# An attention stage with full-row score matmuls and 16-bit transposes throughout, in a two-layer cross-attention and FFN kernel

## The chip, the cores and the metric

The kernel runs on one core of one Trainium2 chip. The metric is the device time of one execution in microseconds (us). A profiled execution gives, beside its time, a span from the first to the last instruction and a record of every instruction and transfer.

## What is computed

The reference is four residual steps on x, 1024 tokens of width 256 (four sequences of 256), in float32. Each step works on a layer norm of x.

```
x = x + L0_xattn(layernorm(x), tokens, ctx, ctx, ctx)     # 4 experts picked by token id, silu(gate) * up, down
x = x + L0_ffn(layernorm(x), gate_cp, up_cp, down_cp)     # dense FFN 256 -> 1024 -> 256, weights from spline points
x = x + L1_xattn(layernorm(x), ctx, Wq, bq, Wkv, bkv, Wp, bp)
x = x + L1_ffn(layernorm(x), ...)                          # shared FFN + 16 routed experts, 8 of 16 used
```

The change is in the third step:

```
q = fq_sym((x @ Wq + bq) * 0.25)        # 16 heads of width 16, rounded to 8-bit steps per row
k, v = fq_sym(k), fq_sym(v)             # from ctx @ Wkv + bkv; v is rounded per column
attn = softmax(q @ k^T)                 # 1024 x 1024 for each of 16 heads
attn = round(attn / s) * s, with s = max(attn) / 255       # per row, 0 to 255
out = attn @ v;  return out @ Wp + bp
```

## The kernel before

The program is written engine by engine (`sync`, `gpsimd`, `scalar`, `vector`, `tensor` blocks), and the engines meet by counting semaphores alone. The order of the work up to the attention scores is one list, `ORDER`, which each engine walks: norm, expert and spline work of L0, keys and values, norm 1, sixteen `gu`/`y` pairs of the dense FFN, norm 2, and the queries. SyncE issues every transfer, in program order, on one queue.

- **Keys and queries as operands.** Rounded values are exact in bf16, and K is split into three bf16 parts of 16 columns, so a head fills 48 of the 64 columns that it has in the tile `wide`; the fourth part is zero for keys. Eight DMA transposes (one for each 128 tokens) turn `wide` into `kT`, in which two heads share the 128 partitions: rows 0 to 47 and 64 to 111 are used. Queries go the same way, through `wide` again, into `qT`.
- **The attention stage** has 128 steps (`STEPS`), g = 8 * head + token tile. In step g, TensorE writes the scores of 128 queries against 1024 keys into one of three PSUM slots (two matmuls of 512 columns, 48 rows), VectorE takes the row maximum, GpSimd (VectorE for g < 8) makes the bias from it (`offset`), and ScalarE takes the exponential into `pu`, scaled so that the row's largest count is 255. TensorE may score step g once the exponential of g - 3 is done.
- **Turning the counts.** Two steps make a pair, and each pair is transposed by DMA into `pT`. Pairs 0 and 2 of every four (`BYTES`) are packed: the counts of both steps lie as bytes in 1024 16-bit words, the transpose goes to `word`, and GpSimd spreads the bytes into `pT` in two casts (`unpack`), six steps behind. Pairs 1 and 3 hold 16-bit counts and are transposed as 2048 columns. `pu` has three buffers, `pT` four.
- **Mixing.** `mix(g - LAG)` multiplies a step's turned counts (eight matmuls with 128 rows and 16 moving columns) with the rounded values. It stands on TensorE's queue right behind the scores of g, so it runs ten steps late (`LAG`).
- **Loads for the last two stages.** Wq, Wp and the weights of the routed FFN have tiles of their own in the region `C`, and all their loads stand on SyncE's queue behind the second residual sum. ScalarE makes their high parts and GpSimd the low parts (`low`) ahead of the attention steps.

## Time and profile before

| | before |
|---|---|
| time, median of 3 runs | 511.88 us (510.87 to 513.03) |
| time of the profiled execution | 512.31 us |
| its span | 510.5 us |
| busy: TensorE / VectorE / ScalarE / GpSimd | 416.1 / 400.5 / 318.5 / 241.1 us |
| first score matmul to last transposed pair | 218.46 to 404.6 us |

The busy times are of the whole span, and no engine is full over all of it. What a change is worth is read in its own stage: there, in the profile's timeline and its chain of work, one sees which engine or transfer each instruction waited for. The granted clock of TensorE is a share of 2.4 GHz; in this kernel it is 1.00 or 0.50 (1.2 GHz), and a mean over a window that holds both lies between.

### The profile page before, as it was taken

The page shows a single profiled execution, that of the slowest core. Times are in us where ns is not written, and L with a number is a line of the kernel's source. Part 1 is how long each engine was busy: PE and PEld are TensorE (multiplying, and loading weights), DVE is VectorE, ACT ScalarE, POOL GpSimd, SP SyncE. Part 2 cuts the span into 40 slices and gives each one's busy share as a digit, 9 for nine tenths or more (in the row PEclk, how much of TensorE's full clock was granted, in tenths as well). Part 3 has the DMA queues.
Part 4 walks back from the last instruction along what each step waited for, and adds up shares of the span by engine and source line. Part 5 has one row for each costly group of instructions (what it writes and reads, how often), then busy time and mean ns, then how long its engine had stood idle before and what let it go on. Part 6 is the DMA issues. An engine that isn't in the chain of part 4 may idle for free.

```text
span 510.5 us, 7374 instructions
## 1 busy us (share of the span) xinstructions
PE 416.1 (82%) x2556; PEld 257.0 (50%) x2556; DVE 400.5 (78%) x555; ACT 318.5 (62%) x523; POOL 241.1 (47%) x270
## 2 busy tenths in 40 slices
PE   1677889597999947069999999999999669899985
PEld 1566778586878837012222323322222458566664
DVE  5799998638683377979988989999898376599994
ACT  3545552551222236069988989999888734799971
POOL 1756652402530004814555555655555730299980
PEclk9989999977999998555555555555555577999998
DMA  8711000000008019778788867778886600244432
GB/s 291 310 35 49 1 1 1 0 0 2 0 1 157 9 44 214 138 147 138 137 142 150 135 134 151 145 138 141 150 135 134 104 0 2 88 165 150 143 121 82
DMA packets 130693, 52.15 MB, mean 102 GB/s; under 512 B 119120, under 2 KB 127184, under 8 KB 130016
## 3 DMA queue, kind: packets, MB, share of 16 engines
q1 hardware_dynamic: 130656, 51.68, 46.0%
q8 instruction: 20, 0.33, 0.3%
q14 instruction: 17, 0.14, 0.1%
HBM read 21.19 MB, written 1.11 MB: 44 GB/s over the span
## 4 chain that ended last, share of the span: by engine, by line
PE 27%; DVE 26%; DMA 15%; POOL 13%; ACT 11%; issue 7%; SPq 0%; ACTq 0%; DVEq 0%; POOLq 0%
DVE smax L1035 8%; DMA pT<-pu 7%; ACT pu L722 6%; PE psum L1144 6%; DMA wb<-router_rows 6%; PE psum L1145 6%; PE psum L1299 5%; PE psum L1146 5%; POOL hp L588 5%; POOL pT L382 5%; DVE pl L805 3%; PE psum L1164 3%; DVE prod L845 3%; POOL smax L371 3%; ACT ph L596 2%
## 5 line engine op out<-in xcount | busy, mean ns | idle before, releaser
L722 ACT ACTIVATE pu<-psum,smax,qs 128x1024 uint16<-128x1024 f32 (+1 forms) x128 | 153.7, 1203 | 33.4 <-DVE smax L371 16.2
L1035 DVE TENSOR_REDUCE smax<-psum 128x1 f32<-128x1024 f32 x128 | 156.7, 1224 | 19.8 <-PE psum L1299 15.5
L1299 PE MATMUL psum<-kT,qT 48*128 48x512 bf16 x256 | 131.6, 617 | 30.6 <-DMA qT<-wide 17.0
L1284 PEld LDWEIGHTS psum<-vint,pT 128*128 128x128 f16 x1024 | 37.2, 106 | 103.6 <-issue 98.7
L382 POOL CAST pT<-word 128x1024 uint16<-128x1024 uint8 x64 | 66.3, 1037 | 17.4 <-DMA word<-pu 13.7
L588 POOL TENSOR_TENSOR hp<-hp,wb 128x512 f32<-128x512 f32 x32 | 50.8, 1611 | 33.9 <-DMA wb<-router_rows 33.5
L371 POOL TENSOR_SCALAR smax<-smax,nqs 128x1 f32<-128x1 f32 x120 | 32.1, 267 | 73.3 <-DVE smax L1035 69.5
L1284 PE MATMUL psum<-vint,pT 128*128 128x16 bf16 x1024 | 48.4, 177 | 4.4 <-POOL pT L382 3.6
L805 DVE TENSOR_TENSOR pl<-prod,ph 128x512 fp32r<-128x512 f32 x32 | 38.9, 1216 | 15.1 <-ACT ph L596 15.1
L596 ACT ACTIVATE ph<-prod 128x512 fp32r<-128x512 f32 x32 | 20.2, 632 | 40.6 <-DVE prod L845 39.8
L845 DVE TENSOR_TENSOR prod<-gate_s,psum 128x512 f32<-128x512 f32 x34 | 23.1, 679 | 27.8 <-PE psum L1146 15.7
L1299 PEld LDWEIGHTS psum<-kT,qT 48*128 48x128 bf16 x256 | 16.6, 107 | 46.4 <-ACT pu L722 24.8
L1164 PE MATMUL psum<-idf,xn 128*128 128x128 f32 x64 | 14.9, 425 | 28.4 <-DVE xn L823 26.8
L805 DVE TENSOR_TENSOR el<-hp,eh 128x512 fp32r<-128x512 f32 x32 | 32.8, 1025 | 4.2 <-ACT eh L596 0.6
L639 ACT ACTIVATE gate_s<-psum 128x512 f32<-128x512 f32 x34 | 20.2, 595 | 23.3 <-PE psum L1146 23.2
L515 POOL TENSOR_TENSOR gate_s<-gate_s,mask 128x512 f32<-128x512 f32 x16 | 19.9, 1248 | 26.8 <-ACT gate_s L639 26.8
L1164 PEld LDWEIGHTS psum<-idf,xn 128*128 128x128 f32 x64 | 13.0, 226 | 29.6 <-DVE xn L823 17.7
L1369 PE MATMUL psum<-xlh,e 128*128 128x512 f32 x64 | 25.4, 397 | 0.5 <-DVE prod L845 0.5
L1144 PE MATMUL psum<-hh,w3h 128*128 128x512 f32 x64 | 25.8, 403 | 0.0
L1145 PE MATMUL psum<-hl,w3h 128*128 128x512 f32 x64 | 25.7, 401 | 0.0
L1146 PE MATMUL psum<-hh,w3l 128*128 128x512 f32 x64 | 25.6, 400 | 0.0
L1370 PE MATMUL psum<-xll,e 128*128 128x512 f32 x64 | 25.3, 396 | 0.0
(201 smaller groups left out, 911.8 us busy)
## 6 DMA issues: line engine op xcount, KB each, us to landing
wb<-router_rows SPq DMA_DIRECT2D x16, 512.0 KB, 3.6
cps<-in_cpw SPq DMA_DIRECT2D x3, 1024.0 KB, 12.4
X<-in_x SPq DMA_DIRECT2D x2, 512.0 KB, 4.0
craw<-in_ctx_t SPq DMA_DIRECT2D x1, 1024.0 KB, 7.8
tab<-in_table SPq DMA_DIRECT2D x1, 1024.0 KB, 10.4
side<-in_upper SPq DMA_DIRECT2D x1, 1024.0 KB, 14.4
e1raw<-in_rwg_t SPq DMA_DIRECT2D x2, 512.0 KB, 10.6
e1raw<-in_rw_t SPq DMA_DIRECT2D x2, 512.0 KB, 9.7
```

What stands on the lines that cost most here:

```text
L371: eng.tensor_scalar(smax[g % 4][:, 1:2], smax[g % 4][:, 0:1], nqs[:, t, h:h + 1], LOG255, ALU.mult, ALU.add).then_inc(S["maxed"], 1)
L382: eng.tensor_copy(o, w.bitcast(U8).rearrange("p (k a) -> p a k", a=2)[:, g % 2, :]).then_inc(S["unpacked"], 1)
L588: pool.tensor_tensor(hp[u], hp[u], half(wb[e % 2][:, :], k % 2), ALU.mult).then_inc(S["scaled"], 1)
L722: act.activation(counts(g), slot(g), ACT.Exp, bias=smax[g % 4][:, 1:2], scale=qs[:, t, h:h + 1], accum_out=zsum[h % 3][:, t:t + 1]).then_i ...
L805: dve.tensor_tensor(o, plain(a), plain(b), ALU.subtract).then_inc(S[name], k)
L1035: dve.reduce_max(smax[g % 4][:, 0:1], slot(g), AX.X).then_inc(S["reduced"], 1)
L1144: pe.matmul(o, lhs[0], rhs[0], start=start, stop=False, skip_group_check=not group)
L1145: pe.matmul(o, lhs[0], rhs[1], start=False, stop=False, skip_group_check=not group)
L1146: return pe.matmul(o, lhs[1], rhs[0], start=False, stop=stop, skip_group_check=not group)
L1164: mm = pe.transpose(bank[n % RING][:, t * P:(t + 1) * P], src[:, 4 * h + t, k * P:(k + 1) * P], idf[:, :])
L1284: mm = pe.matmul(mixed[h % 2][:, t * HD:(t + 1) * HD], p[:, c * P:(c + 1) * P], vint[:, c, h * HD:(h + 1) * HD], start=c == 0, stop=c == N ...
L1299: mm = pe.matmul(slot(g)[:, b * HALF:(b + 1) * HALF], qT[rows, h // 2, t * P:(t + 1) * P], kT[rows, h // 2, b * HALF:(b + 1) * HALF], star ...
```

## The change

Four things are done together.

1. The score matmuls take all 128 rows. `kT` becomes two tiles: `kT[0]` has the even head of each pair of heads and zeros in rows 64 to 127, `kT[1]` zeros in rows 0 to 63 and the odd head. `qT` is read whole, so that the other head's query rows meet zeros. GpSimd makes the two tiles: a memset of half of `kT[1]`, a copy of the transposed odd heads, a memset of half of `kT[0]`.
2. No pair is packed (`BYTES = ()`): all 64 transposes carry 2048 16-bit columns, and the 64 casts of GpSimd go.
3. `LAG` is 8 in place of 10.
4. The second key tile takes the space of other tiles. Wq and its bias are loaded earlier, ahead of the key transposes. The raw weights of the later stages lie in the region `R`, over the normalised input `xn`, and so their loads wait until the last transposed block of norm 2 has been read. GpSimd's bias addition and its `low` steps wait until both halves of the rounded queries are ready (`q_ready` 2).

```diff
-BYTES = (0, 2)
-LAG = 10
+BYTES = ()
+LAG = 8
...
-        kT = place("B", "kT", [P, HEADS // 2, T], BF16)
+        kT = [place("B", "kT0", [P, HEADS // 2, T], BF16), place("O", "kT1", [P, HEADS // 2, T], BF16)]
...
             sp.wait_ge(S["kv_plain"], 8)
+            load(wqraw[:, :, :], wq.rearrange("(k p) n -> p k n", p=P), "wq_in")
+            load(bqb[:, :], row(bq, D), "wq_in")
             sp.wait_ge(S["k_ready"], 3)
             for t in range(NT):
-                sp.dma_start_transpose(kT[:, :, t * P:(t + 1) * P],
+                sp.dma_start_transpose(kT[0][:, :, t * P:(t + 1) * P],
                                        wide[:, t, :, :].rearrange("p h w -> p (h w)")).then_inc(S["k_turned"], 16)
 
             sp.wait_ge(S["residual"], 2)
-            load(wqraw[:, :, :], wq.rearrange("(k p) n -> p k n", p=P), "wq_in")
-            load(bqb[:, :], row(bq, D), "wq_in")
+            sp.wait_ge(S["drained"], drained(FIRST[("norm", 2, 3)]))
             load(wpraw[:, :, :], wp.rearrange("(k p) n -> p k n", p=P), "moe_in")
...
-            pool.wait_ge(S["residual"], 2)
             pool.wait_ge(S["k_ready"], 3)
+            pool.wait_ge(S["v_round"], 2)
+            pool.memset(kT[1][0:SLOT, :, :], 0.0).then_inc(S["k_split"], 1)
+            pool.wait_ge(S["k_turned"], 16 * NT)
+            pool.wait_ge(S["k_split"], 1)
+            pool.tensor_copy(kT[1][SLOT:P, :, :], kT[0][SLOT:P, :, :]).then_inc(S["k_split"], 1)
+            pool.wait_ge(S["k_split"], 2)
+            pool.memset(kT[0][SLOT:P, :, :], 0.0).then_inc(S["k_split"], 1)
+            pool.wait_ge(S["k_split"], 3)
             pool.wait_ge(S["wq_high"], 1)
...
-
+            pool.wait_ge(S["q_ready"], 2)
             pool.wait_ge(S["norm_ready"], 12)
...
-            pe.wait_ge(S["k_turned"], 16 * NT)
+            pe.wait_ge(S["k_split"], 3)
...
-                rows = slice(SLOT * (h % 2), SLOT * (h % 2) + 3 * HD)
...
-                    mm = pe.matmul(slot(g)[:, b * HALF:(b + 1) * HALF], qT[rows, h // 2, t * P:(t + 1) * P],
-                                   kT[rows, h // 2, b * HALF:(b + 1) * HALF], start=True, stop=True)
+                    mm = pe.matmul(slot(g)[:, b * HALF:(b + 1) * HALF], qT[:, h // 2, t * P:(t + 1) * P],
+                                   kT[h % 2][:, h // 2, b * HALF:(b + 1) * HALF], start=True, stop=True)
```

GpSimd's queue between the key rounding and the attention steps, before (`wide` and `kraw` hold the keys; `wql` is the low part of Wq):

```order
L536 TENSOR_TENSOR kraw<-kraw,wide 128x2048 x2
L542 TENSOR_TENSOR wql<-wqraw,wqh 128x512
L548 TENSOR_TENSOR X<-X,bpb 128x2048
L553 TENSOR_TENSOR wpl<-wpraw,wph 128x512
L553 TENSOR_TENSOR swl<-swraw,swh 128x512
```

The same place of the queue in the changed kernel (`kT_111` is `kT[0]`, `kT_112` is `kT[1]`):

```order
L541 TENSOR_TENSOR kraw<-kraw,wide 128x2048 x2
L546 MEMSET kT_112 64x8192
L549 COPY kT_112<-kT_111 64x8192
L551 MEMSET kT_111 64x8192
L554 TENSOR_TENSOR wql<-wqraw,wqh 128x512
L560 TENSOR_TENSOR X<-X,bpb 128x2048
L565 TENSOR_TENSOR wpl<-wpraw,wph 128x512
```

Three operations of 8192 elements in each of 64 partitions now stand between the keys and the low part of Wq.

SyncE's queue from the last key transposes to the first pairs of counts, before, with what a row waits for in brackets (`e1raw` are the routed experts' first weights, four loads of 512 KB, of which two stand here):

```order
L405 DMA wqraw<-in_wq 128x2x256 [waits residual]
L405 DMA bqb<-in_bq 128x256
L405 DMA wpraw<-in_wp 128x2x256
L405 DMA bpb<-in_bp 128x256
...
L405 DMA e1raw<-in_rwg_t 64x16x128
L405 DMA e1raw<-in_rw_t 64x16x128
L453 DMA_TRANSPOSE qT<-wide 128x8x128 [waits q_ready] x8
L463 DMA_TRANSPOSE word_125<-pu_117 128x8x128 [waits exped]
L468 DMA_TRANSPOSE pT_121<-pu_118 128x16x128 [waits exped]
```

The same place in the changed kernel (the loads of Wq and its bias now stand ahead of the key transposes):

```order
L409 DMA wpraw<-in_wp 128x2x256 [waits drained,residual]
L409 DMA bpb<-in_bp 128x256
...
L409 DMA e1raw<-in_rwg_t 64x16x128
L409 DMA e1raw<-in_rw_t 64x16x128
L458 DMA_TRANSPOSE qT<-wide 128x8x128 [waits q_ready] x8
L473 DMA_TRANSPOSE pT_125<-pu_122 128x16x128 [waits exped]
L473 DMA_TRANSPOSE pT_126<-pu_123 128x16x128 [waits exped]
```

The sixteen loads still stand ahead of the query transposes. What is new is the wait on `drained` at their head, and that every pair of counts goes as 128x16x128.

## Rows read from the trace of the kernel before

**Rows 1.** The page's head: the span.

```profile
span 510.5 us, 7374 instructions
```

**Rows 2.** Windows, attention: stretch, us, busy of PE, PEld, DVE, ACT, POOL, clock, DMA, GB/s.

```profile
300.00:400.00 100.00, 92.79 (x724) 30.02 (x722) 89.34 (x99) 90.57 (x143) 56.21 (x107) 0.50 0.80 141
```

**Rows 3.** Chain that ended last, attention: start us, us, what.

```profile
277.31 1.30 ACT pu L722 x2
...
282.87 1.30 ACT pu L722 x2
...
284.22 1.04 PE psum L1299 x2
...
285.29 1.24 DVE smax L1035
...
286.94 1.04 POOL pT L382
...
288.23 5.98 DMA pT<-pu
```

**Rows 4.** Timeline, two exponentials on ScalarE and a run of maxima on VectorE.

```profile
271.54 1.21 ACT L722 ACTIVATE pu<-psum,smax,qs 128x1024 uint8<-128x1024 f32 x1 [0.22 <-POOL smax L371]
...
272.74 1.20 ACT L722 ACTIVATE pu<-psum,smax,qs 128x1024 uint8<-128x1024 f32 x1
```

```profile
230.55 3.76 DVE L1035 TENSOR_REDUCE smax<-psum 128x1 f32<-128x1024 f32 x3
```

**Rows 5.** Tile pT: issues (ns min/median/max), landing; window over one 16-bit transpose.

```profile
L468 SPq DMA_TRANSPOSE pT<-pu x32: 1749/1912/3078, 226.5 to 400.4; - x32
...
DMA to landing us min/median/max: 4.2/4.5/6.1
```

```profile
289.50:292.00 2.50, 2.33 (x16) 0.56 (x13) 2.40 (x4) 2.40 (x5) 1.29 (x2) 0.50 1.11 211
```

**Rows 6.** Windows outside attention, columns as in rows 2.

```profile
46.00:48.00 2.00, 0.97 (x4) 0.86 (x5) 1.74 (x3) 1.64 (x4) 1.26 (x2) 1.00 0.00 0
...
428.00:430.00 2.00, 2.00 (x9) 1.63 (x9) 1.22 (x9) 0.31 (x1) 0.00 (x0) 0.56 0.00 0
```

**Rows 7.** GpSimd, VectorE, TensorE and SyncE around the dense FFN; the cast of attention by line.

```profile
98.56 1.80 POOL L529 MEMSET wide<- 128x2048 bf16 x1
...
146.28 4.12 POOL L536 TENSOR_TENSOR kraw<-kraw,wide 128x2048 f32<-128x2048 f32 x1 [5.15 <-DVE wide L910]
```

```profile
L382 POOL CAST pT<-word 128x1024 uint16<-128x1024 uint8 x64 | 66.3, 1037 | 17.4 <-DMA word<-pu 13.7
```

```profile
147.70 3.25 DVE L805 TENSOR_TENSOR pl<-prod,ph 128x512 fp32r<-128x512 f32 x1 [0.70 <-ACT ph L596]
...
169.37 0.69 DVE L805 TENSOR_TENSOR pl<-prod,ph 128x512 fp32r<-128x512 f32 x1 [0.70 <-ACT ph L596]
```

```profile
171.76 0.28 PE L1144 MATMUL psum<-dnh,ph 128*128 128x256 f32 x1
```

```profile
L430 SPq DMA_TRANSPOSE kT<-wide x8: 1318/1336/1341, 154.2 to 163.8; - x8
...
DMA to landing us min/median/max: 3.3/3.4/3.4
```

**Rows 8.** VectorE, SyncE and TensorE around the late loads; a window behind the loads.

```profile
196.04 0.69 DVE L805 TENSOR_TENSOR hl<-psum,hh 128x512 fp32r<-128x512 f32 x1 [0.16 <-ACT hh L596]
```

```profile
188.63 0.43 SPq L405 DMA_DIRECT2D wpraw<-in_wp  x1
...
201.39 2.41 SPq L405 DMA_DIRECT2D e1raw<-in_rw_t  x1
210.95 10.91 SPq L453 DMA_TRANSPOSE qT<-wide  x8
```

```profile
208.00:212.00 4.00, 0.00 (x0) 0.00 (x0) 3.93 (x4) 0.00 (x0) 4.00 (x4) 0.50 0.07 16
```

```profile
218.46 2.71 PE L1299 MATMUL psum<-kT,qT 48*128 48x512 bf16 x6 [16.97 <-DMA qT<-wide]
```

More of the change, by code:

```diff
@@ L174, in build @@
         X = place("", "X", [P, NT, D], FP32)
+        at["R"] = at[""]
         xn = place("", "xn", [P, NT, D], FP32)
@@ L222, in build @@
         dst = [place("A", f"dst{n}", [P, HALF], FP32R) for n in range(2)]
+        at["O"] = at["K"]
         kraw = place("K", "kraw", [P, NT, D], FP32)
@@ L230, in build @@
         at["B"] = base
-        kT = place("B", "kT", [P, HEADS // 2, T], BF16)
+        kT = [place("B", "kT0", [P, HEADS // 2, T], BF16), place("O", "kT1", [P, HEADS // 2, T], BF16)]
+        wqraw = place("B", "wqraw", [P, NK, D], FP32)
+        wqh = place("B", "wqh", [P, NK, D], FP32R)
+        wql = place("B", "wql", [P, NK, D], FP32R)
+        bqb = place("B", "bqb", [P, D], FP32)
         at["P"] = at["B"]
@@ L249, in build @@
         at["C"] = base + 54 * 1024
-        wqraw = place("C", "wqraw", [P, NK, D], FP32)
-        wqh = place("C", "wqh", [P, NK, D], FP32R)
-        wql = place("C", "wql", [P, NK, D], FP32R)
-        wpraw = place("C", "wpraw", [P, NK, D], FP32)
+        wpraw = place("R", "wpraw", [P, NK, D], FP32)
+        swraw = place("R", "swraw", [P, NK, 2, HID], FP32)
+        s2raw = place("R", "s2raw", [P, D], FP32)
+        wgraw = place("R", "wgraw", [P, NK, NE], FP32)
+        wdraw = place("R", "wdraw", [P, NK, 2 * LAT], FP32)
+        wuraw = place("R", "wuraw", [P, D], FP32)
+        assert at["R"] <= at["H"]
+        e1 = place("C", "e1", [P, NE, 2, HID], FP32R)
+        e1raw = place("C", "e1raw", [P, NE, 2, HID], FP32)
+        assert at["C"] <= at["O"] - NT * D * 8
+        at["C"] = at["O"]
         wph = place("C", "wph", [P, NK, D], FP32R)
         wpl = place("C", "wpl", [P, NK, D], FP32R)
-        bqb = place("C", "bqb", [P, D], FP32)
         bpb = place("C", "bpb", [P, D], FP32)
-        swraw = place("C", "swraw", [P, NK, 2, HID], FP32)
         swh = place("C", "swh", [P, NK, 2, HID], FP32R)
         swl = place("C", "swl", [P, NK, 2, HID], FP32R)
-        s2raw = place("C", "s2raw", [P, D], FP32)
         s2h = place("C", "s2h", [P, D], FP32R)
         s2l = place("C", "s2l", [P, D], FP32R)
-        wgraw = place("C", "wgraw", [P, NK, NE], FP32)
         wgs = place("C", "wgs", [P, NK, 2, NE], FP32R)
         wgh, wgl = wgs[:, :, 0, :], wgs[:, :, 1, :]
-        wdraw = place("C", "wdraw", [P, NK, 2 * LAT], FP32)
         wdh = place("C", "wdh", [P, NK, 2 * LAT], FP32R)
         wdl = place("C", "wdl", [P, NK, 2 * LAT], FP32R)
-        wuraw = place("C", "wuraw", [P, D], FP32)
         wuh = place("C", "wuh", [P, D], FP32R)
@@ L273, in build @@
         biasb = place("C", "biasb", [P, NE], FP32)
-        e1 = place("C", "e1", [P, NE, 2, HID], FP32R)
         e2 = place("C", "e2", [P, NE, 2, LAT], FP32R)
-        e1raw = place("C", "e1raw", [P, NE, 2, HID], FP32)
-        e2raw = place("C", "e2raw", [P, NE, LAT], FP32)
+        e2raw = place("G", "e2raw", [P, NE, LAT], FP32)
         at["D"] = base
@@ L315, in build @@
             "kv_plain", "k_biased", "k_scales", "k_steps", "k_ready", "v_round", "wkv_high", "wkv_low",
-            "wq_high", "wq_low", "bp_added", "q_ready", "k_turned", "q_turned0", "q_turned1",
+            "wq_high", "wq_low", "bp_added", "q_ready", "k_turned", "k_split", "q_turned0", "q_turned1",
             "scored", "reduced", "maxed", "exped", "landed0", "landed1", "landed2", "unpacked", "mix_done", "head_out",
```

## The prediction

> **What bounds the kernel now.** I read the page's head and the windows first, then the chain of work that ended last, then the timeline of each engine around the places that the change touches. The span is 510.5 us [rows 1]; the profiled execution took 512.31 us, so 1.8 us lie around the span, and it stands 0.4 us above the median of the runs shown (511.88). All sums below are made against 512.31.
>
> The attention stage is where most of the change lies. It runs from the first scores at 218.46 [rows 8] to the issue of the last pair of counts at 400.4 [rows 5], 181.9 us for 128 steps. No engine is full there: TensorE is busy 93% and ScalarE 91% of the window, VectorE 89%, the DMA engines 80% [rows 2]. What sets the pace is a loop. The chain comes back to ScalarE's exponentials after 282.87 - 277.31 = 5.56 us, and goes through the scores (1.04), the maximum (1.24) and a cast of GpSimd (1.04) [rows 3]: the bias of a step stands behind a cast on GpSimd's queue. The loop takes 5.56 us for four steps, 1.39 a step, and 128 of those are 177.9 us. The other 4.0 us are the filling of the pipeline at both ends and some waits for late transposes.
>
> TensorE's clock is 0.50 there, 1.2 GHz, from end to end [rows 2]. A matmul of 512 columns takes 427 ns at this clock and 213 at 2.4 GHz, so the pair of score matmuls has 0.43 us to give back, if the clock rises.
>
> **The attention loop after the change.** Without the cast, the loop goes from a step to the one three later, since there are three PSUM slots: exponential with its handover 1.30, scores 1.04, maximum 1.24 [rows 3], one bias, and the handovers. The 5.56 us less these three and the cast leave 0.94 us for two biases and seven handovers; with one bias and fewer handovers I take 0.52. At 1.2 GHz that is 4.10 / 3 = 1.37 us a step; at 2.4 GHz it is 3.67 / 3 = 1.22. Then three others stand at nearly the same place. ScalarE can start an exponential 1.20 us after the last (272.74 - 271.54), and VectorE's maxima come three in 3.76 us, 1.25 each [rows 4], with small work at each head's end. A 16-bit transpose moves its 0.52 MB in 2.50 us (211 GB/s over that window) [rows 5], and with every pair 16-bit that is 1.25 a step. I take 1.27 a step with the clock up: 162.6 us, plus the 4.0 for the ends.
>
> The transposes have little air in this. `pu` has three buffers, so ScalarE needs a pair landed two pairs later, 5.1 us at this pace. The usual landing is 4.5 us, but some take up to 6.1 [rows 5]; the chain has one of 5.98 us [rows 3], and four more like it. At the old pace (5.56) such a one cost 0.2 to 0.4 us. Now nearly twice as many transposes are of this kind, and one costs about 0.8: for nine I add 7 us. Attention: 162.6 + 4.0 + 7 = 173.6, so **-8.3 us**. Its bounds: 1.22 a step and no late landing, 160 (-22), and the whole DMA time scaled up, which is a rival below.
>
> **LAG 8** I cost at nothing. The mix of a pair's even step stands behind the scores seven steps after the pair's last exponential begins, of which three are the loop's lead: four steps and a score, 4 x 1.27 + 0.6 = 5.7 us, against a landing of 4.5. If landings took 6.1, TensorE would wait 0.4 us each time. The transpose's own wait on `mix_done` of four pairs back falls two steps earlier and holds nobody. The drain is as before: the last pair was 16-bit already. With full rows the weight loads and columns are the same in number, so at one clock the score matmuls cost the same.
>
> **The key tiles, +3.1 us.** GpSimd's three new operations start at 154.2, when the third key part is written (SyncE's first key transpose) [rows 7]. From a cast of 1024 elements in 1.04 us and a memset of 2048 in 1.80 us [rows 7] I take 0.85 ns an element, 7.0 us each. The memset of `kT[1]` runs to 161.2. The copy waits for the last key transpose, 163.8 + 3.4 = 167.2, and runs to 174.2; the second memset to 181.2, ahead of the last blocks of norm 2 at 196 [rows 8]. They hide behind the FFN's matmuls, but they disturb VectorE. The subtraction `pl` takes 0.69 us alone, and took 3.25 when GpSimd's subtraction of 146.28 to 150.40 ran: it ended at 150.95, just behind GpSimd [rows 7]. The copy will hold the `pl` of 169.37 in the same way until 174.2 + 0.6 = 174.8, where TensorE wanted it at 171.76 [rows 7]: +3.1 us, and all behind it is later by as much. Its bounds: nothing, if the copy falls between two `pl`, and +10.8 if it goes at the pace of that subtraction (4.12 us for 2048, so 16 us for 8192, less the same slack).
>
> For the memsets, if they held VectorE too, each would cost some 2.5 us, +5 together, and that is in the range; no row shows a memset beside this kind of subtraction, and I take 0. The Trainium skill, "SBUF — State Buffer", on the shared port pair, says that a GpSimd instruction and a VectorE one with two SBUF inputs exclude each other only where the GpSimd one reads SBUF. By that rule the copy costs its 3.1 and the memsets nothing; on the subtraction the trace agrees (3.25 against 0.69).
>
> **The late loads, +3.5 us.** The loads of `wpraw` and all behind it were issued from 188.63. They now wait for the last `hl` of norm 2, 196.04 + 0.69 = 196.73 [rows 8]: 8.1 us later. Wq, which went ahead of them, does not matter, since the engines were not full then. The data of the last `e1raw` was in at 208.3 (7% of the window from 208 is used) and will be in at 216.4; SyncE is done issuing it at 203.8 + 8.1 = 211.9 [rows 8]. The query transposes stand behind, on the same queue. They were issued from 210.95, eight in 10.91 us, and the scores began 7.5 us later with the fourth landed [rows 8]. Now the first finds the engines busy until 216.4; four at 1.25 to 1.36 us are 5.0 to 5.4, and with 0.7 for the end the scores begin near 222.0: **+3.5 us**. VectorE will have the rounded queries earlier, since GpSimd no longer works beside it then, but these loads are the later ones. If they were not, the gain would be up to 3 us (-3).
>
> GpSimd's `low` steps now run from `q_ready` 2 on, under the first eight steps, whose bias VectorE makes: 11 us of cover. If it were gone, the overhang would fall on step 8, a few us once.
>
> **Sum.** -8.3 + 3.1 + 3.5 = -1.7, so 510.6 us for the profiled execution, and **510.2** as a median.
>
> **The rivals.**
>
> *The clock stays at 1.2 GHz.* Nothing in this trace shows that rows decide it. What it shows: TensorE half idle and the clock at 1.00 (46 to 48 us), and TensorE full and the clock falling to 1.2 GHz in the window from 428 us, behind router matmuls of 32 columns [rows 6]. So busy time alone is not what decides, and 93% busy with 48 rows stays at 0.50 [rows 2]; that the 48 rows are the reason is a guess, though the likelier one. Then attention is 128 x 1.38 + 4.0 + 3 = 183.6 (+1.7) and the sum 512.3 + 1.7 + 6.6 = 520.6: slower. It decides wherever the clock rises in less than a third of the steps.
>
> The Trainium skill, "TensorE: Matmul & The Clock Gate", part 1, lets the clock follow how busy the array has been and names no rows. By that rule the change leaves the clock as it is and the time is this rival's; on busy time the trace disagrees (0.93 busy, 0.50 granted).
>
> *The DMA engines become the bound.* 80% of 100 us went to 36 pairs, half of them packed [rows 2]: 54 halves, 1.48 us each. At that price 64 pairs take 128 x 1.48 = 190 us, +8 on the stage and 527 in all. Against it: the share counts more than one for a full queue (1.11 in the window over one transpose, which was done in 2.50 us [rows 5]). It decides if a transpose takes over 2.8 us.
>
> *The clock rises and the stage before hides its costs:* `pl` and the copy miss each other, or the query transposes are not held. 512.3 - 8.3 + 0 to 3 = 504 to 507.
>
> **How the numbers follow.** A measurement of this kernel tells about 0.5% from no change (2.6 us). Clock up with the costs as worked out: 0.58, around 510.2, its own range 505 to 516; 0.24 of it faster, 0.27 within, 0.07 slower. Clock stays down: 0.22, slower. DMA bound: 0.08, slower. Costs hidden: 0.12, faster. So faster 0.36, same 0.27, slower 0.37. The range 503 to 521 takes in the likeliest case, the hidden costs and nearly all of the cold clock, and leaves out the DMA bound and tails of both.
>
> **What would show it.** Right: a clock of 1.00 from some steps into attention, no GpSimd in its chain, about 1.3 us a step, one `pl` near 170 us that takes over 5 us, and first scores near 225 (218.5 + 6.6). Wrong: a clock of 0.50 or one that goes up and down; DMA share at 1 with ScalarE waiting on transposes in the chain; or memsets with a long `pl` beside them.

## The result, and the profile after

| | before | after |
|---|---|---|
| time, median (runs of one chip, taken in turn) | 511.38 us (509.72 to 513.03, 4 runs) | 520.71 us (518.40 to 524.18, 4 runs) |
| profiled execution / its span | 512.31 / 510.5 us | 521.81 / 520.0 us |
| first scores to issue of the last pair | 218.46 to 400.35, 181.9 us | 229.43 to 410.9, 181.5 us |

The ratio of after to before is 1.0188, with a 95% interval of 1.0118 to 1.0258. The changed kernel is slower by 9 us, where the forecast was 1.7 us faster. Single executions of some kernels come out 8 to 9 us longer at times; the medians and ranges below have them, the ratios leave them out.

The span tells which parts of it moved.

```profile
span 520.0 us, 7286 instructions
```

It is 9.5 us longer than before [rows 1]. The first scores start 11.0 us later, the attention stage takes 0.4 us less, and what follows it gives back 1.1 us. So next to nothing was gained in attention, and all of the loss lies ahead of it. Of the 11.0 us, 0.7 are there already at the `pl` that the copy holds (it starts at 170.06, before at 169.37), 5.1 come between that `pl` and the end of the last `hl` of norm 2 (32.49 us, 27.36 before), and 5.2 between the last `hl` and the first scores (26.9 us, 21.7 before).

**Ahead of attention, the key tiles.** Next come GpSimd's three new operations, VectorE's `pl` beside them, TensorE behind the held one, and the windows from there on (columns as in rows 2).

```profile
154.63 6.92 POOL L546 MEMSET kT<- 64x8192 bf16 x1 [3.73 <-DVE wide L922]
168.50 7.01 POOL L549 COPY kT<-kT 64x8192 bf16<-64x8192 bf16 x1 [6.95 <-DMA kT<-wide]
175.57 6.92 POOL L551 MEMSET kT<- 64x8192 bf16 x1
```

```profile
157.52 0.69 DVE L817 TENSOR_TENSOR pl<-prod,ph 128x512 fp32r<-128x512 f32 x1 [0.70 <-ACT ph L608]
...
170.06 6.00 DVE L817 TENSOR_TENSOR pl<-prod,ph 128x512 fp32r<-128x512 f32 x1 [0.70 <-ACT ph L608]
...
177.35 0.69 DVE L817 TENSOR_TENSOR pl<-prod,ph 128x512 fp32r<-128x512 f32 x1 [0.70 <-ACT ph L608]
...
183.44 0.69 DVE L817 TENSOR_TENSOR pl<-prod,ph 128x512 fp32r<-128x512 f32 x1 [0.70 <-ACT ph L608]
```

```profile
176.11 0.58 PE L1156 MATMUL psum<-dnh,ph 128*128 128x256 f32 x1 [3.45 <-DVE pl L817]
```

```profile
170.00:174.00 4.00, 2.66 (x12) 1.85 (x10) 3.94 (x1) 0.63 (x2) 4.00 (x1) 1.00 0.00 0
174.00:178.00 4.00, 1.89 (x9) 1.89 (x10) 3.30 (x3) 0.63 (x1) 3.94 (x2) 0.70 0.00 0
178.00:182.00 4.00, 4.00 (x20) 3.50 (x20) 0.04 (x1) 0.60 (x1) 4.00 (x1) 0.87 0.01 2
```

These answer to rows 7. One `pl` took 6.00 us instead of 0.69, and ended just behind the copy; the `pl` beside the first memset and the one beside the second took 0.69. In the kernel before, the `pl` behind that of 169.37 came 4.13 us later and the next 4.13 us after that. Here the steps are 177.35 - 170.06 = 7.29 and 183.44 - 177.35 = 6.09. The first holds the wait on the copy, 3.16 us longer. The second holds something else: TensorE stood still for 3.45 us, its granted clock fell (a mean of 0.70 and 0.87 in the two windows behind, where the kernel before has 1.00), and the next stretch of the FFN, part of it at 1.2 GHz, took 1.96 us more.

**Ahead of attention, the loads.** SyncE's queue between norm 2 and the scores, and the first scores; they answer to rows 8.

```profile
202.64 0.38 SPq L409 DMA_DIRECT2D wpraw<-in_wp  x1
...
213.03 2.80 SPq L409 DMA_DIRECT2D e1raw<-in_rw_t  x1
215.88 11.44 SPq L458 DMA_TRANSPOSE qT<-wide  x4
```

```profile
L458 SPq DMA_TRANSPOSE qT<-wide x8: 1309/1334/5893, 215.9 to 231.5; - x8
```

```profile
229.43 1.87 PE L1310 MATMUL psum<-kT,qT 128*128 128x512 bf16 x4 [21.70 <-DMA qT<-wide]
```

The sixteen loads start 14.0 us later than before. The query transposes behind them are issued from 215.88, and one of them was stuck for 5.89 us behind the loads. TensorE waited for them for 21.70 us.

**Attention.** The windows of the stage.

```profile
225.00:300.00 75.00, 56.95 (x446) 25.23 (x446) 62.40 (x73) 61.18 (x97) 13.54 (x43) 0.58 1.02 186
300.00:400.00 100.00, 76.92 (x712) 38.43 (x713) 88.09 (x100) 88.77 (x145) 19.06 (x72) 0.66 1.09 189
```

GpSimd's share is gone (19 us instead of 56 in the second window), the DMA engines move 189 GB/s instead of 141 [rows 2], and the clock is neither 0.50 nor 1.00: it goes up and down. Five shorter windows show two such turns.

```profile
298.00:302.00 4.00, 2.62 (x31) 1.44 (x30) 4.00 (x5) 3.57 (x6) 0.79 (x3) 0.93 1.29 155
302.00:306.00 4.00, 3.22 (x26) 1.43 (x25) 2.87 (x4) 3.50 (x6) 0.53 (x2) 0.50 1.08 229
...
346.00:350.00 4.00, 2.63 (x39) 1.55 (x37) 3.96 (x7) 4.00 (x7) 0.97 (x4) 0.96 1.14 213
350.00:354.00 4.00, 2.43 (x31) 1.45 (x32) 3.97 (x5) 4.00 (x9) 0.89 (x4) 1.00 1.12 209
...
358.00:362.00 4.00, 3.05 (x29) 1.50 (x26) 2.53 (x4) 3.63 (x7) 0.53 (x2) 0.50 1.05 217
```

The chain of work over one such cycle (start us, us, what) shows both paces and the waits between them.

```profile
296.46 6.02 DMA pT<-pu
302.50 1.30 ACT pu L734 x2
303.85 1.05 PE psum L1310 x2
304.92 1.24 DVE smax L1047
306.24 0.28 POOL smax L375
306.54 1.30 ACT pu L734 x2
...
346.52 2.41 ACT pu L734 x4
348.98 2.37 ACT pu L734 x3
...
351.51 6.23 DMA pT<-pu
357.76 1.30 ACT pu L734 x2
...
368.49 6.32 DMA pT<-pu
```

At 1.2 GHz the loop is exponential, scores, maximum, bias: 306.54 - 302.50 = 4.04 us for three steps, 1.35 a step. With the clock up, ScalarE's exponentials stand back to back, two in 2.41 to 2.46 us. Mostly every 16 to 20 us a pair lands after 5.6 to 6.3 us, and ScalarE waits for it. The list of waits in the stage and the landing times of `pT` say how often.

```profile
ACT pu L734 <- DMA pT<-pu: 8.1, 8, 1.5
```

```profile
L473 SPq DMA_TRANSPOSE pT<-pu x64: 1317/2024/3609, 234.7 to 410.9; - x64
...
DMA to landing us min/median/max: 4.3/4.5/6.3
```

### The profile page after: what moved, and what is told of

It is laid out like the page before. It is cut to its first block, busy times and chain, and to the rows that moved or that the text cites. A ratio compares the mean times of both kernels' runs of the same rounds, so it can differ in the third digit from the quotient of the medians.

```text
span 520.0 us, 7286 instructions
## 1 busy us (share of the span) xinstructions
PE 390.8 (75%) x2556; PEld 272.2 (52%) x2556; DVE 397.5 (76%) x555; ACT 315.7 (61%) x523; POOL 192.0 (37%) x209
## 4 chain that ended last, share of the span: by engine, by line
DVE 27%; PE 23%; DMA 19%; ACT 15%; issue 7%; POOL 6%; SPq 2%; DVEq 0%; ACTq 0%; POOLq 0%
ACT pu L734 11%; DMA pT<-pu 10%; DVE smax L1047 7%; DMA wb<-router_rows 6%; PE psum L1156 5%; POOL hp L600 5%; DVE pl L817 5%; PE psum L1157 5%; PE psum L1310 5%; PE psum L1158 5%; DVE prod L857 3%; PE psum L1176 3%; ACT ph L608 2%; SPq L458 2%; DMA toki<-in_tok 2%
## 5 line engine op out<-in xcount | busy, mean ns | idle before, releaser
L1047 DVE TENSOR_REDUCE smax<-psum 128x1 f32<-128x1024 f32 x128 | 154.3, 1220 | 33.9 <-PE psum L1310 32.9
L734 ACT ACTIVATE pu<-psum,smax,qs 128x1024 uint16<-128x1024 f32 x128 | 153.4, 1201 | 32.7 <-DVE smax L375 14.1
L1310 PE MATMUL psum<-kT,qT 128*128 128x512 bf16 x256 | 117.6, 559 | 57.4 <-ACT pu L734 34.9
L1296 PEld LDWEIGHTS psum<-vint,pT 128*128 128x128 f16 x1024 | 52.5, 110 | 65.7 <-issue 44.2
L817 DVE TENSOR_TENSOR pl<-prod,ph 128x512 fp32r<-128x512 f32 x32 | 45.9, 1436 | 15.1 <-ACT ph L608 15.1
L1310 PEld LDWEIGHTS psum<-kT,qT 128*128 128x128 bf16 x256 | 16.4, 107 | 73.5 <-ACT pu L734 46.1
L1156 PE MATMUL psum<-dnh,ph 128*128 128x256 f32 x64 | 19.3, 301 | 10.7 <-DVE pl L817 10.7
## 6 DMA issues: line engine op xcount, KB each, us to landing
cps<-in_cpw SPq DMA_DIRECT2D x3, 1024.0 KB, 12.8
tab<-in_table SPq DMA_DIRECT2D x1, 1024.0 KB, 10.8
e1raw<-in_rw_t SPq DMA_DIRECT2D x2, 512.0 KB, 10.7
```

Of the source, the lines that this page charges most:

```text
L734: act.activation(counts(g), slot(g), ACT.Exp, bias=smax[g % 4][:, 1:2], scale=qs[:, t, h:h + 1], accum_out=zsum[h % 3][:, t:t + 1]).then_i ...
L817: dve.tensor_tensor(o, plain(a), plain(b), ALU.subtract).then_inc(S[name], k)
L1047: dve.reduce_max(smax[g % 4][:, 0:1], slot(g), AX.X).then_inc(S["reduced"], 1)
L1156: pe.matmul(o, lhs[0], rhs[0], start=start, stop=False, skip_group_check=not group)
L1296: mm = pe.matmul(mixed[h % 2][:, t * HD:(t + 1) * HD], p[:, c * P:(c + 1) * P], vint[:, c, h * HD:(h + 1) * HD], start=c == 0, stop=c == N ...
L1310: mm = pe.matmul(slot(g)[:, b * HALF:(b + 1) * HALF], qT[:, h // 2, t * P:(t + 1) * P], kT[h % 2][:, h // 2, b * HALF:(b + 1) * HALF], sta ...
```

## The experiments

Each ratio is to the kernel before, run on the same chip in the same call. "First scores" is the first weight load for a score matmul (0.03 us ahead of the matmul in the two kernels above; ten of these traces lack the record of the first matmul itself), and "stage" the time from there to the issue of the last pair. Both come from one profiled execution of each kernel; the two profiles of the kernel with one score matmul more differ by 1.2 us in the stage, so a difference of 1 or 2 us in that column is not clear of noise. The changed kernel was not run again beside these: a difference to its 520.71 us is one between medians of different calls, and its own four runs span 5.8 us.

| kernel | median us (range; runs) | ratio (95%) | first scores | stage |
|---|---|---|---|---|
| loads early | 511.81 (510.42 to 515.93; 10) | 1.0007 (0.998 to 1.0034) | 220.3 | 182.3 |
| copy in pieces | 515.07 (513.56 to 519.07; 9) | 1.0057 (1.0025 to 1.0088) | 222.6 | 182.9 |
| 48 rows, all 16-bit | 513.13 (511.56 to 520.89; 10) | 1.0040 (1.0012 to 1.0068) | 220.8 | 183.0 |
| 128 rows, packed | 521.60 (518.56 to 522.72; 4) | 1.0178 (1.0105 to 1.0251) | 227.2 | 180.0 |
| early and pieces | 505.54 (505.24 to 507.20; 4) | 0.9895 (0.9849 to 0.9942) | 214.7 | 180.7 |
| + fourth count buffer | 500.87 (500.19 to 503.52; 4) | 0.9807 (0.9754 to 0.9860) | 213.3 | 174.5 |
| 48 rows, fourth buffer | 507.78 (504.67 to 508.79; 10) | 0.9909 (0.9877 to 0.9940) | 217.4 | 176.9 |
| 48 rows, scores twice | 600.6 (1) | | 217.7 | 272.0 |
| fourth buffer, scores twice | 505.42 (1) | | 214.5 | 178.5 |
| fourth buffer, one score matmul more | 497.91 (1) | | 213.5 | 173.5 |
| the same, timed | 500.99 (499.19 to 502.72; 6) | 0.9812 (0.9787 to 0.9837) | 214.5 | 174.7 |
| the same, LAG 10 | 499.40 (498.73 to 500.75; 4) | 0.9785 (0.9764 to 0.9805) | 213.6 | 174.5 |
| fourth buffer, a filler matmul | 502.76 (501.97 to 502.96; 4) | 0.9809 (0.9765 to 0.9854) | 214.6 | 174.3 |

### 1. The loads where they were

```diff
             sp.wait_ge(S["residual"], 2)
+            for n in range(2):
+                for m, w in ((0, rwg_t), (1, rw1_t)):
+                    load(e1raw[n * LAT:(n + 1) * LAT, :, m, :], w, "e1_in")
             sp.wait_ge(S["drained"], drained(FIRST[("norm", 2, 3)]))
             load(wpraw[:, :, :], wp.rearrange("(k p) n -> p k n", p=P), "moe_in")
```

The four large loads of `e1raw`, whose tiles don't lie over `xn`, go ahead of the new wait.

> The changed kernel with the four e1raw loads issued right behind the second residual sum, ahead of the wait on the last block of norm 2, as they lie in space of their own. If the late loads hold the query transposes (my theory for 5 us of the loss before attention), the eight query transposes are issued without back-pressure in about 11 us in place of 16.9, the first scores come 5 to 8 us earlier than 229.4 (221 to 224), and the time falls by as much, to 513 to 516. Rival: VectorE's rounding of the queries or ScalarE's wait on the small loads is just as late, and the first scores move by under 2 us.

Measured 511.81 us, 8.9 less than the changed kernel. The queue of SyncE at the same place:

```profile
212.85 10.93 SPq L458 DMA_TRANSPOSE qT<-wide  x8
```

The eight transposes take 10.93 us again, not 16.94, and the scores begin 9.1 us sooner, at 220.3. The copy still stood in its place here, with one `pl` of 5.20 us, and 0.8 of the 9.1 us are there already at the end of the last `hl` (201.71 instead of 202.55). The other 8.2 are what the late loads had cost, in two parts: from the last `hl` to the scores it takes 26.9 us in the changed kernel, 21.7 in the kernel before and 18.6 here. So against the kernel before they cost 5.2 us, and they hid a gain of 3.1. The gain is that VectorE rounds the queries without GpSimd beside it: the longest step of the rounding took 2.71 us in the kernel before, with GpSimd at work until 214.79, and takes 0.69 here. That step before:

```profile
212.62 2.71 DVE L1001 TENSOR_SCALAR wide<-qraw 128x1024 bf16<-128x1024 f32 x1
```

### 2. The copy in eight pieces

```diff
-            pool.tensor_copy(kT[1][SLOT:P, :, :], kT[0][SLOT:P, :, :]).then_inc(S["k_split"], 1)
+            for c in range(8):
+                pool.tensor_copy(kT[1][SLOT:P, c, :], kT[0][SLOT:P, c, :]).then_inc(S["k_split"], 1)
```

> The changed kernel with GpSimd's copy of the odd heads in eight pieces of 1024 elements. Theory: the copy of 7 us holds one subtraction of VectorE for 6.0 us, TensorE stands idle for it and its clock falls behind that; with pieces, VectorE gets in between two, the pl takes under 1.6 us, the clock stays at 1.00 from 170 to 186, and the time falls by 5 us (515 to 516). Rival: GpSimd's queue keeps the port from piece to piece, or the two memsets cost as well, and the gain is under 2 us.

Measured 515.07 us, 5.6 less than the changed kernel. The two `pl` beside the pieces:

```profile
168.69 1.10 DVE L818 TENSOR_TENSOR pl<-prod,ph 128x512 fp32r<-128x512 f32 x1 [0.70 <-ACT ph L609]
172.83 1.37 DVE L818 TENSOR_TENSOR pl<-prod,ph 128x512 fp32r<-128x512 f32 x1 [0.70 <-ACT ph L609]
```

A `pl` now waits for one piece at most, and TensorE is not stopped behind it: its clock is 1.00 from 174 to 186 us. The copy itself is slower, 8.86 us in all instead of 7.01, and the two memsets stand as they did. From the start of the first of these `pl` to the end of the last `hl` it takes 27.29 us, as in the kernel before (27.36; 32.49 in the changed kernel). So the whole cost of the key tiles was the hold of one long copy, with the cold clock behind it.

### 3. One half of the attention change at a time

All pairs 16-bit and LAG 8 on 48 rows (the kernel before with these two lines), and 128 rows with the packing and LAG 10 (the changed kernel with the two lines turned back).

```diff
-BYTES = (0, 2)
-LAG = 10
+BYTES = ()
+LAG = 8
```

> The kernel before with nothing but BYTES = () and LAG = 8: 48-row scores, all transposes 16-bit, no cast. It has none of the costs ahead of attention. Theory: the loop without the cast is 1.35 us a step (the changed kernel shows 4.04 us for three steps between its late transposes) and the clock stays at 0.50 throughout; late transposes take 3 to 5 us back; attention 177 to 181 us in place of 181.9, time 507 to 511. If the full load of transposes were the brake, it would be slower than before: 514 or more. If 48 rows are not what holds the clock down, but the cast was, the clock rises here as well, to 0.6.

> The changed kernel with the packing and LAG 10 put back: full rows alone, with the costs ahead of attention. Theory: the cast holds the loop at 1.39 us a step at 1.2 GHz, and what the clock gives is seen by itself; if the clock stays at 0.50 at that pace, attention takes 182 us as before and the time is that of before plus 10, 521 to 522. If full rows raise the clock by themselves, the loop loses 0.43 us in four steps (1.28 a step) and the time is 510 to 514.

On 48 rows the time was 513.13 us, a ratio of 1.0040: taking 64 casts off GpSimd won nothing. The profile shows what came in their place: a clock of 0.50 throughout, and `ACT pu <- DMA pT<-pu` of 7.3 us in 9 waits. (Its profiled execution was 515.98, 2.8 above its median.) With 128 rows and the packing the stage was 180.0 us, the waits on transposes 3.4 us, and the clock 0.56 to 0.66: full rows alone let the clock rise in spells only, and by one profile of each took 1.9 us off the stage. The time, 521.60 us, is no better than that of the changed kernel.

### 4. Both repairs, then a fourth count buffer

The first two together, and then a fourth `pu` buffer with LAG 9, so that ScalarE needs a pair landed three pairs later instead of two.

```diff
-LAG = 8
+LAG = 9
-        pu = [place("P" if n == 2 else "B", f"pu{n}", [P, 2 * T], U16) for n in range(3)]
+        pu = [place("P" if n >= 2 else "B", f"pu{n}", [P, 2 * T], U16) for n in range(4)]
...
-                    if t % 2 == 0 and g >= 6:
+                    if t % 2 == 0 and g >= 8:
-                        act.wait_ge(*landed(g // 2 - 3))
+                        act.wait_ge(*landed(g // 2 - 4))
```

> The changed kernel with both repairs ahead of attention: the e1raw loads behind the second residual sum and the copy in eight pieces. If the two costs are apart from each other, the gains of the two runs add up (8.9 and 5.6 us by the medians): about 506, faster than before by 1%. Rival: the earlier loads only filled time that the copy had opened, and the sum is short of that: 509 to 512.

> The same with a fourth count buffer (pu, in space of the raw queries that are dead then) and LAG 9, so that ScalarE may run four pairs ahead of a landed transpose in place of three. Theory: the 8 waits of ScalarE on late transposes, 8.1 us in the changed kernel, and the fall of the clock behind them are what keeps attention at 181 us; without them the stage takes 168 to 174 us, the clock is up for longer, and the time is 497 to 502. Rival: the DMA engines are full with 16-bit transposes (share 1.0 to 1.1), a fourth buffer only moves the wait, ScalarE still waits for 5 us or more in all, and the time is that of the three-buffer kernel within 2 us.

The two repairs together gave 505.54 us, 15.2 less than the changed kernel, where the two alone had given 8.9 and 5.6; the stage was 180.7 and ScalarE still waited 8.1 us for transposes. The fourth buffer took these waits away and 6.2 us off the stage, which is the price that the late transposes had. (LAG 9 came with it, and the two were not tried apart; one more step of LAG changed nothing in part 7.) The windows:

```profile
225.00:300.00 75.00, 58.27 (x550) 31.01 (x560) 70.12 (x79) 71.15 (x114) 14.96 (x56) 0.64 1.11 196
300.00:380.00 80.00, 63.99 (x588) 33.90 (x600) 74.73 (x84) 76.42 (x121) 15.85 (x60) 0.60 1.13 197
```

ScalarE is now busy 95% of both, at a clock that is still no higher than 0.64.

### 5. The same on 48 rows, and the rows against the busy time

The fourth buffer on 48 rows (the edit above on the kernel of part 3), and that kernel with three buffers and each score matmul issued twice (the second overwrites the first).

```diff
-                    mm = pe.matmul(slot(g)[:, b * HALF:(b + 1) * HALF], qT[rows, h // 2, t * P:(t + 1) * P],
-                                   kT[rows, h // 2, b * HALF:(b + 1) * HALF], start=True, stop=True)
+                    for _ in range(2):
+                        mm = pe.matmul(slot(g)[:, b * HALF:(b + 1) * HALF], qT[rows, h // 2, t * P:(t + 1) * P],
+                                       kT[rows, h // 2, b * HALF:(b + 1) * HALF], start=True, stop=True)
```

> 48-row scores, 16-bit transposes, fourth count buffer, LAG 9: nothing of the key tiles. Theory: at 0.50 clock the loop of 1.35 us a step is the bound, and without the waits on late transposes (7.3 us in nine places with three buffers) attention takes 128 x 1.35 + 4 = 177 us and the time is 506 to 508. Rival (full DMA engines): no gain over 513.

> The 48-row, 16-bit kernel with every score matmul issued twice into the same place (same result), so that TensorE has no idle time at all at 1.2 GHz. Theory (rows decide, not busy time): the clock stays at 0.50, a step costs 4 x 0.427 us and the mixing, 2.1 us in all, and attention takes 265 to 280 us (time near 600). Rival (busy columns decide, and 48 rows were only too short a job): the clock goes to 1.00, a step takes 1.3 us, and the time is 505 to 515.

48 rows with four buffers took 507.78 us, and 183.0 - 176.9 = 6.1 us less of stage than with three: late transposes cost the same on either number of rows. The kernel with the same buffers on 128 rows (500.87) is 6.9 us shorter. Its stage accounts for 2.4 of them, and the scores begin 4.1 us sooner, most of it behind the last `hl` (17.9 us to the scores, 21.4 here). By the traces that part is the 3 us of part 1 again, GpSimd's work out of the way of the rounding, and not the rows; no run changed that order alone. The windows of the doubled kernel, and of the same doubling on 128 rows (part 6):

```profile
225.00:300.00 75.00, 75.00 (x402) 25.05 (x401) 47.09 (x53) 47.48 (x74) 8.19 (x31) 0.50 0.71 130
```

```profile
300.00:380.00 80.00, 70.26 (x698) 38.67 (x708) 74.25 (x81) 76.24 (x119) 15.48 (x60) 1.00 1.15 194
```

TensorE without a pause, mostly on 48 rows, stays at 0.50 for the whole stage; with the score matmuls on 128 rows it holds 1.00 while it is busy 70.26 of 80 us. With single score matmuls and four buffers on both sides it is 0.50 on 48 rows and 0.60 to 0.64 on 128. So it is the rows and not the busy time that keep the kernel before at 1.2 GHz.

### 6. The clock held up

To hold the clock, TensorE was given more to do on top of the best kernel so far: each score matmul twice, only the second one twice, or a matmul of 384 columns into unused columns of a bank behind each step's mix.

```diff
                     mm = pe.matmul(slot(g)[:, b * HALF:(b + 1) * HALF], qT[:, h // 2, t * P:(t + 1) * P],
                                    kT[h % 2][:, h // 2, b * HALF:(b + 1) * HALF], start=True, stop=True)
+                mm = pe.matmul(slot(g)[:, b * HALF:(b + 1) * HALF], qT[:, h // 2, t * P:(t + 1) * P],
+                               kT[h % 2][:, h // 2, b * HALF:(b + 1) * HALF], start=True, stop=True)
```

> The four-buffer kernel with full rows, and every score matmul issued twice into the same place (same result). Theory (full rows raise the clock, and it falls only because TensorE has too little to do once it is fast): the clock rises within the first steps and stays at 1.00 to the end of attention. A step's scores then take as long as two cold ones (1.04), so the loop stays at 1.35 us and the stage at 174 to 180 us. Rival (something else takes the clock down, such as the late transposes or the mixing): the clock goes up and down as in the four-buffer kernel (0.62), and each fall costs, since four cold matmuls take 1.9 us: 190 us and more for the stage. With 48 rows the same doubling stayed at 0.50 and took 600.6 us.

> The same with one of the two score matmuls issued a second time: 1536 score columns a step. Theory: the clock stays up; scores 0.82 us at 2.4 GHz, loop (4.10 - 0.22) / 3 = 1.29 us, attention 128 x 1.29 + 4 = 169 us against 174.1, time 493 to 498. Rival: the clock still falls now and then, a cold step takes 1.7 us of TensorE, and the stage is 176 us or more.

The filler, behind the mix of every step that is not a head's last:

```diff
+                    if (g - LAG) % NT < NT - 1:
+                        pe.matmul(bank[6 + (g - LAG) // NT % 2][:, P:P + 384], qT[:, h // 2, t * P:(t + 1) * P],
+                                  kT[h % 2][:, h // 2, 0:384], start=True, stop=True)
```

> The four-buffer kernel with one matmul of 384 columns more behind each mixing (seven steps of eight), into an unused part of the mixing's PSUM bank: work that nobody reads, in time in which TensorE waits for a slot. It adds nothing to the loop. Theory: the clock stays at 1.00 for most of attention, a step takes 1.22 to 1.27 us (loop, ScalarE at 1.20, transposes 2.45 a pair), the stage 160 to 167 us against 174.1, and the time is 487 to 494. Rival 1: 384 columns are not enough, the clock stays near 0.62 and the cold steps are longer (1.28 + 0.32 us of TensorE, 1.6): the stage takes 185 us or more, 510 and up. Rival 2: the clock holds, but the DMA engines do not follow below 1.33 us a step, ScalarE waits for transposes, and the gain is under 3 us.

> The version with the clock fully up (one of the two score matmuls repeated, four count buffers, eight mixes plus one behind), now timed against the kernel before. If its single time of 497.91 us stands, the ratio is 0.970 to 0.978 and it beats the version without the repeated matmul (500.87) by 2 to 4 us. If the single time was a lucky one, it comes out at 500 to 501.

The windows of the kernel with one matmul more, timed:

```profile
225.00:300.00 75.00, 55.52 (x611) 31.52 (x622) 71.69 (x81) 72.92 (x117) 14.82 (x56) 1.00 1.13 196
300.00:380.00 80.00, 57.67 (x648) 32.17 (x658) 73.26 (x84) 74.12 (x119) 15.61 (x59) 1.00 1.16 197
```

The clock is 1.00 in both windows, and the stage takes 174.7 us, where it took 174.5 at 0.60 to 0.64. The first single time of this kernel, 497.91, was a low one: six further runs have a median of 500.99, the same as without the extra matmul (500.87). So the expectation of 169 us for the stage was a miss, and so was the hope for a gain. The filler, which adds nothing to the loop, had a clock of 0.97 and 0.91 in the same windows and gave 502.76 us with a stage of 174.3, where 160 to 167 was expected; ScalarE waited 5.8 us for transposes in it. Its ratio, 0.9809, is that of the kernel without it (0.9807). Each score matmul twice held 1.00 as expected, with a stage of 178.5 us. Once four buffers are there, a clock that stays up or nearly so is worth nothing that can be measured; all that full rows are worth is the step from 0.50 throughout to a clock that rises at times, 176.9 - 174.5 = 2.4 us of the stage.

### 7. Whether the waiting mixes hold the stage

With the clock up, the mixes on TensorE's queue waited for transposes. LAG 10 in place of 9, and nothing else:

> The same with LAG 10 in place of 9. Theory (with the clock up, the mixes on TensorE's queue wait for transposes that land late, 8.4 and 3.9 us of waits on pT, and through them the next scores): one more step of delay takes most of these waits away, attention falls from 173.1 to 169 to 171 us and the time is 1 to 4 us less. Rival (the transposes themselves, 2.45 us a pair with their pauses, set the pace, and the waiting mixes only show it): attention stays at 172.5 to 174 us and the time within 1 us.

The waits on `pT` in the stage, LAG 9 and then LAG 10, with the windows of LAG 10:

```profile
PEld psum L1297 <- DMA pT<-pu: 19.2, 17, 3.1
PE psum L1297 <- DMA pT<-pu: 13.1, 10, 3.0
```

```profile
PEld psum L1297 <- DMA pT<-pu: 9.6, 6, 3.0
PE psum L1297 <- DMA pT<-pu: 8.1, 5, 2.9
```

```profile
300.00:380.00 80.00, 59.39 (x657) 33.93 (x667) 75.25 (x85) 76.37 (x122) 16.14 (x61) 0.98 1.16 200
```

Half of the waits went, and the stage stayed at 174.5 (174.7). The time was 499.40 against 500.99, but the intervals of the two ratios overlap. The theory that the lag holds the stage falls. What bounds it is best seen in ScalarE's own group, from 240 to 380 us of this kernel (busy us, mean ns; idle before and its releasers):

```profile
L735 ACT ACTIVATE pu<-psum,smax,qs 128x1024 uint16<-128x1024 f32 x107 | 128.6, 1203 | 5.5 <-DMA pT<-pu 2.3 <-POOL smax L375 1.5
```

107 steps in 140 us are 1.31 a step, of which 5.5 / 107 = 0.05 is idle: ScalarE is 96% busy, with 1.20 us for each exponential and a little for the read of its sum. The transposes stand close behind: the engines move 200 GB/s here, and in an undisturbed microsecond of the changed kernel 216. A shorter exponential was not tried. The rest, 174.5 - 128 x 1.31 = 7 us, lies at the two ends of the stage.

## Why the prediction was wrong

**The step that failed** is the last choice in "The attention loop after the change": that the clock is up over the stage, with -8.3 us as its term. Measured was -0.4. The price at either clock was right: 1.35 us a step at 1.2 GHz (forecast 1.37), and two exponentials in 2.41 to 2.46 us with the clock up (forecast 1.22 a step, with ScalarE and the transposes close behind it). What failed is the assumption that the clock, once the rows allow it, stays. It rises, and falls again: over the whole stage of the changed kernel the granted clock has a mean of 0.62, so it was up for about a quarter of the time. In both turns shown above TensorE had been busy two thirds of the time or less with the clock up (2.62 of 4 us; 2.63, then 2.43), since the faster pace leaves it less to do, and the fall came as the transposes paused (302 and 356 to 357 us). Which of the two drops it these rows alone don't say; in part 6 the pauses are still there, and one more matmul a step keeps the clock at 1.00.

**Even a held clock would not have given the term.** In the stage with four buffers it changed 174.5 to 174.7 us with one score matmul more, and to 174.3 with the filler. The forecast's pace of 1.27 a step came out as 1.31 with the clock fully up, 128 x 0.04 = 5 us, and the 4.0 us for the two ends as 7. (The extra score matmul is part of the loop there; the filler is not.) Not tried was a held clock with three buffers.

**Late transposes, +7,** were right in mechanism and size. The changed kernel has 8 waits with 8.1 us in all, and the fourth buffer took 6.2 us off the stage at 128 rows, 6.1 at 48.

**LAG 8 at nothing** was not tried by itself. The kernels with LAG 8, 9 and 10 all show TensorE waiting for `pT` (11.4 us of weight loads in the changed kernel, where the forecast had 0.4 a late landing), and taking half of such waits away in part 7, from LAG 9 to 10, left the stage as it was.

**The key tiles, +3.1.** The hold itself was forecast to a tenth: the step from the held `pl` to the next is 3.16 us longer, the copy ran at 0.86 ns an element, and both memsets cost nothing, as taken. (Its upper bound is added up wrong: 16 us less the slack of 7.0 - 3.1 = 3.9 is 12.1, not 10.8. Nothing rests on it.) The Trainium skill's rule on the shared port pair ("SBUF — State Buffer") agrees with the trace here on both counts, the copy that reads SBUF (6.00 us for a `pl`) and the memset that doesn't (0.69 us). What the term left out is TensorE's clock. The 3.45 us of standing still brought it down in the middle of the FFN, for 1.96 us more, and so the term was 5.1 in the trace and 5.6 by the medians of part 2. The prediction looked for the clock in attention alone.

**The late loads, +3.5.** 5.2 in the trace. The queue behaved as forecast (issue right behind the last `hl`, the transposes behind the loads), but one transpose took 5.89 us to issue. And the larger omission is what stood in the prediction only as a bound, "the gain would be up to 3 us": that gain was there, 3.1 us, and the late loads hid it. In all they cost 8.2 us in the trace, and 8.9 by the medians of part 1. (The terms 216.4, 5.0 to 5.4 and 0.7 make 222.1 to 222.5, not 222.0, so +3.6 to +4.1.)

**The rivals.** "The clock stays at 1.2 GHz" gave 520.6 for the profiled execution, which took 521.81. It was to decide wherever the clock rises in less than a third of the steps, and by this condition it did. That it comes so near is luck: the stage came out at 181.5 and not 183.6, and the part ahead of it at +11.0 and not +6.6. The range up to 521 took in the measured 520.71 at its edge by the same luck. That the 48 rows kept the clock down before, which the prediction called a guess, is shown by part 5. The Trainium skill, "TensorE: Matmul & The Clock Gate", part 1, which lets the clock follow how busy the array has been, does not tell apart the two kernels of part 5: by it, a TensorE that is busy 75.00 of 75 us would be at full clock, and the trace has 0.50. The DMA bound (190 us of stage) did not come: the transposes moved 186 to 200 GB/s at 1.31 to 1.38 us a step.

**What the signs said.** No GpSimd cast in the chain, one `pl` over 5 us near 170, a clock "that goes up and down": the last of these was named as a sign against the forecast, and it decided.

## What to carry to other kernels

Before counting on a faster clock, ask what the engine does when the pace is the faster one, and what the next engine allows: here the exponentials, 1.20 us each, keep ScalarE 96% busy, and a faster clock was worth about 2 us of a 182 us stage. Cost a stall of TensorE with the cold stretch behind it, not with its length alone (3.2 us became 5.1). And of a change in several parts, try each part alone: the two preparations cost 9 and 5.6 us and could both be had for nothing, a gain of 3 us (GpSimd's work moved off VectorE's rounding) lay hidden under one of them, and the largest gain, a fourth buffer under late transposes (6 us), was not part of the change.

## What the runs showed of the hardware

**Rows and the clock.** Score matmuls on 48 rows kept TensorE at 1.2 GHz in all four kernels that have them, also at 75.00 of 75 us busy (600.6 us in all); on 128 rows with one matmul more it was at 2.4 GHz with 55.52 of 75 us busy.

**Transposes pause at regular distances.** In the changed kernel the chain has pairs that land late at 242.96, 262.42, 279.46, 296.46, 335.59, 351.51, 368.49 and 385.48 us, mostly 16 to 20 us apart (they land 5.6 to 6.3 us later). At each the engines move almost nothing for 1 to 2 us and then catch up. The windows around one in the changed kernel:

```profile
355.00:356.00 1.00, 0.79 (x10) 0.46 (x10) 1.00 (x2) 1.00 (x3) 0.14 (x2) 1.00 1.20 216
356.00:357.00 1.00, 0.55 (x2) 0.11 (x2) 1.00 (x2) 0.40 (x2) 0.20 (x1) 0.77 2.10 13
357.00:358.00 1.00, 0.67 (x10) 0.22 (x8) 0.67 (x3) 0.24 (x1) 0.27 (x1) 0.50 0.72 161
```

216 GB/s become 13 for a microsecond, and the share of 2.10 there shows transfers that are queued and don't move. In the changed kernel, with 20 matmuls and weight loads a step, the distance is about 12.8 steps, in the kernel with one score matmul more (22) about 11.7, and in the one with 24 a step on 48 rows about 10.7. Each makes about 256 such instructions of TensorE. The profile has a queue that keeps this count. Its line in the pages of the changed kernel, of the one with one score matmul more and of the one with each twice:

```profile
q8 instruction: 20, 0.33, 0.3%
```

```profile
q8 instruction: 21, 0.34, 0.3%
```

```profile
q8 instruction: 22, 0.36, 0.3%
```

The three issue 2 x 2556, 2 x 2684 and 2 x 2812 matmuls and weight loads, 20.0, 21.0 and 22.0 times 256, and the queue moves as many packets, of 16 KB each. In the changed kernel its packets of the stage start at 246.8, 266.6, 283.2, 300.6, 320.0, 336.8, 355.7, 372.8 and 389.8 us, and within 1 us of each the transposes stop, for 1.1 to 1.8 us. So the pauses come with the packets that by their name and count bring TensorE its next instructions. Why the transposes stop for them is open. A fourth buffer covers the pauses; three don't.
